# Embedding as three matmul passes over high and low parts, tokens streaming

## What was changed

The embedding is turned round. The weights are split once into a high part (rounded to fp32r) and a low part (the rest), and so is each transposed tile of x: ACT writes the high part as it did the copy before, and DVE subtracts it from PSUM for the low part. PE then does high x high, low x high and high x low, with the weights standing and both tiles' 256 tokens streaming: 18 matmuls instead of 12. The result lies with features on partitions, so ACT copies it out and PE turns it back with two transposes, behind the first group of the keys. DVE's order in a step changes: the first two subtractions stand around the first mask, the second mask now comes behind the first maximum, and the normalizing of z2 and the row sums move from the step's end to behind the maxima.

```diff
+            def take_h(m):                                  # ACT
+                act.wait_ge(proj_ready, m.count(1, 1))
+                until(act, hb_ready, m.count(1, 0))
+                act.activation(hT[:, :, :], h_ps[:, :].rearrange("p (e t) -> p e t", t=P), ACT.Copy).then_inc(hT_done, 1)
...
-            def project(m, e):
...
-                for h in range(HALVES):
-                    pe.wait_ge(xT_done, m.count(4, 2 * e + h + 1))
-                    for k in range(h * KT // 2, (h + 1) * KT // 2):
-                        mm = pe.matmul(h_ps[:, e * D:(e + 1) * D], xT[:, e, k, :], twT[:, k, :],
-                                       start=(k == 0), stop=(k == KT - 1))
+            def project(m):
...
+                def product(k, w, xs):
+                    return pe.matmul(h_ps[:, :], w[:, k, :], xs[:, k, :, :].rearrange("p e t -> p (e t)"),
+                                     start=(k == 0 and w is tw_hi and xs is xT_hi), stop=(k == KT - 1 and xs is xT_lo))
+
                 for h in range(HALVES):
+                    pe.wait_ge(xT_done, m.count(4, 2 + h + 1))
                     for k in range(h * KT // 2, (h + 1) * KT // 2):
+                        product(k, tw_hi, xT_hi)
+                for k in range(KT):
+                    product(k, tw_lo, xT_hi)
+                for h in range(HALVES):
+                    pe.wait_ge(xT_lo_done, m.count(4, 2 + h + 1))
+                    for k in range(h * KT // 2, (h + 1) * KT // 2):
+                        mm = product(k, tw_hi, xT_lo)
                 mm.then_inc(proj_ready, 1)
+
+            def turn_h(m):
+                pe.wait_ge(hT_done, m.count(1, 1))
+                until(pe, h0_done, m.count(2, 0))
+                for e in range(2):
+                    mm = pe.transpose(hb_ps[:, e * P:(e + 1) * P], hT[:, e, :], ident[:, :])
+                mm.then_inc(hb_ready, 1)
...
             def values(n, a):
                 if n.plus(2).real():
-                    pe.wait_ge(xT_done, n.count(4, a + 9))
+                    pe.wait_ge(xT_lo_done, n.count(4, a + 9))
...
             def scores(n):
                 pe.wait_ge(kq_done, n.count(4, 4))
                 until(pe, z2T_done, n.count(2, -4))
+                if n.plus(1).real():
+                    pe.wait_ge(h0_done, n.count(2, 4))
...
                     for i in range(PAIRS):                  # PE's step
                         keys(key, i)
+                        if i == 0 and emb.real():
+                            turn_h(emb)
...
             def add_bias(m, e):
                 if e == 0:
-                    dve.wait_ge(proj_ready, m.count(2, 2))
-                dve.tensor_tensor(h0[:, m.tile(e) % HALF_W, :], h_ps[:, e * D:(e + 1) * D], tok_bias[:, :],
+                    dve.wait_ge(hb_ready, m.count(1, 1))
+                dve.tensor_tensor(h0[:, m.tile(e) % HALF_W, :], hb_ps[:, e * D:(e + 1) * D], tok_bias[:, :],
                                   ALU.add).then_inc(h0_done, 1)
+
+            def split_x(m, e, h):                           # DVE
+                until(dve, proj_ready, m.count(1, 0))
+                dve.wait_ge(xT_done, m.count(4, 2 * e + h + 1))
+                k = slice(3 * h, 3 * h + 3)
+                dve.tensor_tensor(xT_lo[:, k, e, :], xT_ps[e][h][:, 0:3 * P].rearrange("p (k t) -> p k t", t=P),
+                                  xT_hi[:, k, e, :].bitcast(F32), ALU.subtract).then_inc(xT_lo_done, 1)
...
             def step(n):                                    # DVE's step
+                if emb.real():
+                    split_x(emb, 0, 0)
+                    if n.real():
+                        apply_mask(n, 0)
+                    split_x(emb, 0, 1)
+                if last.real() and n.k >= DUOS - 1:
+                    finish_z2(last)
...
                 elif n.real():
-                    apply_mask(n, 0)
+                    if not emb.real():
+                        apply_mask(n, 0)
+                    maximum(n, 0)
                     apply_mask(n, 1)
-                    maximum(n, 0)
                     maximum(n, 1)
+                if last.real() and n.k < DUOS - 1:
+                    finish_z2(last)
+                if 0 <= n.k - EARLY_SUMS < SUMS - 2:
+                    sum_row(n.k - EARLY_SUMS)
...
                 if prev.real():
                     add_attention(prev, 0)
                     add_attention(prev, 1)
                 if n.real() and not closing:
                     sum_and_invert(n, 0)
-                    sum_and_invert(n, 1)
+                if emb.real() and not n.first():
+                    split_x(emb, 1, 0)
+                    split_x(emb, 1, 1)
...
+                if n.real() and not closing:
+                    sum_and_invert(n, 1)
...
                 finish_z(n.plus(1))
-                if prev.real():
-                    finish_z2(prev)
```

More of the change, by code:

```diff
@@ L59 @@
 SUMS = GRID
+EARLY_SUMS = DUOS - 1 - (SUMS - 2)
 EARLY = 4
@@ L190, in build @@
         tok_bias = sb("tok_bias", [P, D], at=one)
-        twT = sb("twT", [P, KT, D], at=one)
+        tw_hi = sb("tw_hi", [P, KT, D], F32R, at=one)
+        tw_lo = sb("tw_lo", [P, KT, D], F32R, at=one)
         qk_hi = sb("qk_hi", [P, 2, PAIRS, D], F32R, at=one)
@@ L196, in build @@
         mask = sb("mask", [P, HEADS, IMAGES], at=one)
-        xT = sb("xT", [P, 2, KT, P], at=one)
+        xT_hi = sb("xT_hi", [P, KT, 2, P], F32R, at=one)
+        xT_lo = sb("xT_lo", [P, KT, 2, P], F32R, at=one)
+        hT = sb("hT", [P, 2, P], at=one)
         h0 = sb("h0", [P, HALF_W, D], at=one)
@@ L252, in build @@
         z_ps, z2_ps, t_ps = bank[4], bank[5], bank[6]
+        hb_ps = bank[4][:, 2 * P:4 * P]
         w_ps = [bank[5], bank[6], bank[4]]
@@ L264, in build @@
         xT_ready, xT_done = sem("xT_ready"), sem("xT_done")
-        proj_ready, h0_done = sem("proj_ready"), sem("h0_done")
+        tw_split, xT_lo_done = sem("tw_split"), sem("xT_lo_done")
+        proj_ready, hT_done, hb_ready, h0_done = sem("proj_ready"), sem("hT_done"), sem("hb_ready"), sem("h0_done")
         stats_done = [sem("stats1_done"), sem("stats2_done")]
@@ L592, in _ @@
                 act.wait_ge(prep_pe, i + 1)
-                act.activation(twT[:, 3 * i:3 * i + 3, :], bank[i][:, 0:3 * P].rearrange("p (k e) -> p k e", e=D),
+                act.activation(tw_hi[:, 3 * i:3 * i + 3, :], bank[i][:, 0:3 * P].rearrange("p (k e) -> p k e", e=D),
                                ACT.Copy).then_inc(prep_ev, 1)
@@ L612, in take_x @@
                 act.wait_ge(xT_ready, m.count(4, 2 * e + h + 1))
-                until(act, proj_ready, m.count(2, e - 1))
-                act.activation(xT[:, e, 3 * h:3 * h + 3, :], xT_ps[e][h][:, 0:3 * P].rearrange("p (k t) -> p k t", t=P),
+                until(act, proj_ready, m.count(1, 0))
+                act.activation(xT_hi[:, 3 * h:3 * h + 3, e, :], xT_ps[e][h][:, 0:3 * P].rearrange("p (k t) -> p k t", t=P),
                                ACT.Copy).then_inc(xT_done, 1)
+            def take_h(m):
+                act.wait_ge(proj_ready, m.count(1, 1))
+                until(act, hb_ready, m.count(1, 0))
+                act.activation(hT[:, :, :], h_ps[:, :].rearrange("p (e t) -> p e t", t=P), ACT.Copy).then_inc(hT_done, 1)
             def take_v(n, a):
@@ L674, in step @@
                     take_v(n, 1)
+                    if n.first():
+                        take_x(emb, 1, 0)
+                        take_x(emb, 1, 1)
                     exponent(n, 0)
@@ L679, in step @@
                     exponent(n, 1)
-                if emb.real():
+                if emb.real() and not n.first():
                     take_x(emb, 1, 0)
@@ L687, in step @@
                     take_z2(last)
+                if emb.real():
+                    take_h(emb)
                 if n.real():
@@ L800, in _ @@
                 pe.matmul(bank[3][:, :], ident[:, :], mask[:, :, :].rearrange("p h k -> p (h k)"), start=True, stop=True)
-            pe.wait_ge(prep_ev, 2)
+            pe.wait_ge(tw_split, 2)
             def turn_weights():
                 pe.wait_ge(attn_w_in, 4 * 16)
+                pe.wait_ge(h0_done, 2)
                 for k, raw in enumerate((wq_raw, wk_raw, wv_raw)):
@@ L820, in turn_x @@
                 if e == 0:
-                    until(pe, xT_done, m.count(4, h - 3))
+                    until(pe, xT_lo_done, m.count(4, h - 3))
                     until(pe, kq_done, m.count(4, h - 7))
@@ L827, in turn_x @@
                 mm.then_inc(xT_ready, 1)
-            def project(m, e):
[L831 to L834, removed]
+            def project(m):
+                until(pe, hT_done, m.count(1, 0))
+                if m.plus(-3).real():
+                    pe.wait_ge(h1_done, m.count(2, -4))
+                def product(k, w, xs):
+                    return pe.matmul(h_ps[:, :], w[:, k, :], xs[:, k, :, :].rearrange("p e t -> p (e t)"),
```

(33 more changed lines are left out.)

## The program it belongs to

```python
# x: (64, 3, 224, 224), patches of 16 x 16, so 64 x 196 tokens of 768 values; model width 128
patches = img.reshape(B, C, Hp, p, Wp, p).transpose(0, 2, 4, 1, 3, 5).reshape(B, S, C * p * p)
h = jnp.einsum('bsk,ek->bse', patches, w) + b          # the embedding
h = h + attention(layernorm(h))                        # 8 heads of 64, over the 64 images at each place
h = h + experts(layernorm(h))                          # 6 experts, mean-pooled routing
```

## Where the time went without the edit

| what | value |
|---|---|
| time, median of 3 runs | 1014.2 us (1012.75 to 1016.73) |
| the profiled execution's own time | 1011.91 us |
| its span | 1010.1 us, granted TensorE clock 0.997 |
| PE busy | 991.9 us, 98% |
| DVE busy | 713.6 us, 71% |
| ACT busy | 708.6 us, 70% |
| POOL busy | 227.4 us, 23% |
| share of the chain that ended last on PE | 95% |
| of which the embedding's matmuls (line 838) | 13% |

### One profiled run, no edit

One profiled execution on the slowest core, in us unless ns is written; L12 is line 12 of the kernel. 1 busy time (PEld: TensorE's weight loads), 2 busy tenths in 40 slices (PEclk: granted clock), 3 DMA queues, 4 the chain that ended last, 5 costly groups with the idle time before them and its releaser, 6 DMA issues.

```text
span 1010.1 us, 32976 instructions
## 1 busy us (share of the span) xinstructions
PE 991.9 (98%) x12607; PEld 936.1 (93%) x12607; DVE 713.6 (71%) x2227; ACT 708.6 (70%) x1525; POOL 227.4 (23%) x255
## 2 busy tenths in 40 slices
PE   7999999999999999999999999989999999999998
PEld 5899999999999999999999999987999999999997
DVE  2667666666766666666667777766788888888886
ACT  2666666676666667667667666775788888888885
POOL 3232333323233332223332222351000000000000
PEclk9999999999999999999999999999999999999999
DMA  9844424433441433243313330001011111111111
GB/s 172 127 85 106 85 50 85 88 80 68 88 83 36 85 70 78 50 85 74 78 43 73 81 68 13 13 12 29 17 49 38 44 48 46 33 48 48 41 39 52
DMA packets 120899, 63.36 MB, mean 63 GB/s; under 512 B 97180, under 2 KB 120505, under 8 KB 120761
## 3 DMA queue, kind: packets, MB, share of 16 engines
q1 hardware_dynamic: 120472, 60.98, 29.0%
q10 hardware_dynamic: 288, 0.46, 0.2%
HBM read 48.58 MB, written 12.85 MB: 61 GB/s over the span
## 4 chain that ended last, share of the span: by engine, by line
PE 95%; DVE 1%; ACT 1%; DMA 1%; SPq 1%; issue 0%; POOL 0%; DVEq 0%; ACTq 0%
PE bank L838 13%; PE bank L787 10%; PE bank L789 10%; PE bank L788 10%; PE bank L969 9%; PE bank L825 6%; PE s_ps L898 5%; PE bank L926 5%; PE bank L1094 4%; PE bank L911 4%; PE bank L885 3%; PE s_ps L789 2%; PE s_ps L787 2%; PE s_ps L788 2%; PE bank L886 2%; PE bank L887 2%
## 5 line engine op out<-in xcount | busy, mean ns | idle before, releaser
L730 ACT ACTIVATE g<-bank,b_col 128x392 f32<-128x392 f32 x256 | 150.6, 589 | 56.8 <-PE bank L789 45.7
L525 POOL TENSOR_TENSOR sm<-sm,smax 128x512 f32<-128x512 f32 x98 | 100.3, 1044 | 383.1 <-DVE smax L1212 383.1
L1400 DVE TENSOR_TENSOR g_lo<-g,g_hi 128x392 fp32r<-128x392 f32 x192 | 108.4, 565 | 53.4 <-ACT g_hi L738 50.7
L660 ACT ACTIVATE pT<-bank 128x512 f32<-128x512 f32 x98 | 58.3, 595 | 118.5 <-PE bank L911 118.5
L838 PE MATMUL bank<-twT,xT 128*128 128x128 f32 x1176 | 140.0, 275 | 1.3 <-ACT xT L614 1.3
L838 PEld LDWEIGHTS bank<-twT,xT 128*128 128x128 f32 x1176 | 135.4, 192 | 1.9 <-ACT xT L614 1.5
L638 ACT ACTIVATE qk<-bank 128x512 f32<-128x512 f32 x196 | 113.3, 594 | 12.8 <-PE bank L789 1.5
L532 POOL TENSOR_TENSOR pe_<-pe_,sinv 128x512 f32<-128x512 f32 x98 | 100.4, 1045 | 91.8 <-DVE sinv L1218 91.8
L787 PE MATMUL bank<-zT_hi,qk_hi 128*128 128x256 f32 x392 | 114.7, 293 | 0.9 <-DVE zT_lo L1274 0.9
L789 PE MATMUL bank<-zT_lo,qk_hi 128*128 128x256 f32 x392 | 110.7, 282 | 0.0
L788 PE MATMUL bank<-zT_hi,qk_lo 128*128 128x256 f32 x392 | 110.6, 282 | 0.0
(11 more groups left out here) (160 smaller groups left out, 2357.9 us busy)
## 6 DMA issues: line engine op xcount, KB each, us to landing
xbuf<-in_x SPq DMA_DIRECT2D x78, 448.0 KB, 5.0
h_dram<-h SPq DMA_DIRECT2D x98, 64.0 KB, 2.1
h_in<-h_dram SPq DMA_DIRECT2D x64, 98.0 KB
out<-o_sb SPq DMA_DIRECT2D x64, 98.0 KB
xbuf<-in_x SPq DMA_DIRECT2D x6, 256.0 KB, 6.9
xbuf<-in_x SPq DMA_DIRECT2D x6, 192.0 KB, 6.4
w_raw<-in_L_ffn_W SPq DMA_DIRECT2D x2, 511.5 KB
w_raw<-in_L_ffn_W SPq DMA_DIRECT2D x2, 448.0 KB
```

The lines of the kernel that those rows point to most:

```text
L525: pool.tensor_tensor(sm[:, e, :, :], sm[:, e, :, :], smax[:, e, :].unsqueeze(2).to_broadcast([P, HEADS, IMAGES]), ALU.subtract).then_inc(s ...
L730: act.activation(g[:, ring(j, s, halves, 4), :], bank[ring(j, s, halves, 3)][:, 0:PT], ACT.Gelu, bias=b1_col[:, t:t + 1]).then_inc(gelu_do ...
L1400: dve.tensor_tensor(g_lo[:, b, :], g[:, b, :], g_hi[:, b, :].bitcast(F32), ALU.subtract).then_inc(g_ready, 1)
```

## On the chip

Change in run time: +2.1%.

The changed kernel took 1035.9 us (median of 4 runs, 1033.1 to 1037.8) against 1013.5 us (median of 4) for the kernel before: ratio 1.0214, 95% interval 1.0188 to 1.0239. It is slower by 22 us.

The account below looks back on a forecast made before the run. The prediction took TensorE's instruction stream as the limit: 22 us saved over 49 duos, more than half given back waiting for the second mask, about 7 us left. It forecast 1007 us, range 993 to 1026 us.

Parts of the forecast that it names:

- TensorE sets the time unless it is made to wait: First stage: TensorE, busy 99.86 of 100 us, is the limit, so its instruction stream sets the time unless it waits.
- A net saving of 0.45 us a step: Embedding on TensorE: 2.84 us becomes 2.16, two transposes add 0.23; saves 0.45 us a duo, 22 us over 49.
- The wait for the second mask, 0.2 to 0.4 us: Turning of z: TensorE waits 0.2 to 0.4 us every step for the later second mask, losing over half the saving.
- "If nothing waits" elsewhere: Condition on TensorE's saving of 0.45 us a duo; the only wait counted in the forecast was at the second mask.
- VectorE's 2 us more fit into the step: Four subtractions of about 0.5 us add some 2 us to VectorE's 9 a duo, fitting a step of about 13.6.
- The way to the other side, 1024 us, by a late first mask: New loop delays the first mask; TensorE's waits exceed the saving by 0.2 us a duo; slower by over 0.5%: 0.28.

## Afterwards

### Why the prediction was wrong

The main cause: the change saved far less on TensorE than the embedding's own rows suggest, and made TensorE wait at two places for more than that. A step of 13.57 us became 13.79 us: the embedding went from 2.68 to 2.23 us, turning its result back cost 0.23 us, the first pass waits 0.29 us for the copy of the second tile, and the turning of z waits 0.16 us for the second mask. That is 10 us of the profiled executions' 25.7 us (the medians differ by 22 us). Stalls of TensorE that go with late packets of its instructions are about 8 us more. The start (2.6 us), longer late steps (1.3 us) and the stretch behind the steps (2.7 us, with 6.8 us more at half clock) make up nearly all of the rest.

- **TensorE sets the time unless it is made to wait.** Right for the plain steps. With both waits taken away (the second tile without its high product) and seven more instructions a step, the plain step took 13.33 us, less than before, although VectorE still did all the subtractions.
- **A net saving of 0.45 us a step.** This is the step that failed first. It took the record of 24 matmuls, 2.84 us, as their cost. That record ends later than TensorE is free for the next work: from the embedding's start to the next operation's start it was 2.68 us. Three passes took 2.23 us, start to start, where 2.16 were forecast. The two transposes cost the 0.23 us that were forecast, so 0.22 us was left; the whole saving was 11 us over the stage, not 22.
- **The wait for the second mask, 0.2 to 0.4 us.** The place was right, and the size was 0.16 us. The rows it was taken from gave as little: both masks done at 413.66 us, 1.14 us more work ahead, z turned at 414.66 us, which leaves 0.14 us. And it is not worth its size: with both masks put ahead of the maxima the wait vanished, but the plain step fell by 0.07 us only (1033.1 us in all, not clear of the changed kernel's 1035.9 us), since the later maximum delayed the exponentials, these ScalarE's copy of x, and that the embedding.
- **"If nothing waits" elsewhere.** The larger wait was put at nothing, and it decides the sign: 0.22 us saved and 0.16 us lost would have left a step shorter by 0.06 us. Before, the twelve matmuls began with the first tile, whose copy was long done, and the second tile's copy hid behind them. With both tiles streaming past one standing weight, the first matmul needs both copies, and waits 0.29 us more than before. Letting the first pass read the first tile alone brought 11 us, 1024.8 us; that kernel leaves out a part of the second tile's result, and no run tried an order that computes all of it.
- **VectorE's 2 us more fit into the step.** In a plain step VectorE's busy time grew from 9.12 to 11.79 us, by 2.7 us: four subtractions of 0.54 us, and a slower normalizing of z2 (below). It fit there, and no longer did in the last quarter, where each step also sums a row for 1.07 us. Before, such steps cost nothing; in the changed kernel they take 13.95 instead of 13.79 us, and 14.24 us with the row sums back at their old place. With both masks first, the first pass on one tile and seven more instructions they take 14.12 against 13.33 us.
- **The way to the other side, 1024 us, by a late first mask.** The side was right; the mechanism was not the one: in a plain step the first mask starts 1.22 us after the scores begin, before 1.23 us.

The stalls were in no one's account. They stand at instructions 7 times 256 apart, and come where the packet with the next instructions lands late: at the mixing TensorE stalled in the nine steps in which it landed 12.4 us or more after the start of the values, and not in the two in which it landed by 10.9 us. With seven more instructions a step they moved to places 8 times 256 apart. Why a packet lands late was not settled.

### What to carry to other kernels

Cost a run of matmuls from its start to the start of what follows, not by the busy time of its group: here the difference, 0.16 us a step, was a third of the expected saving. When operands change roles, look again at what the *first* instruction needs: streaming two tiles past one weight joins two waits that were apart. On a full engine behind which others are packed in order, moving one wait away can return part of it elsewhere, as 0.10 of 0.16 us did here, so try the edits together as well as singly. Where an engine stands still without a releaser, look when the packets of its instruction queue land.

### What the runs showed of the hardware

An operation of VectorE took up to three times as long beside GpSimd. All 128x128 normalizings of z and z2 in a stretch of each kernel (minimum/median/maximum ns), before and then changed:

```profile
L1168 DVE TENSOR_SCALAR z<-h,moments,rstd x88: 339/343/349, 205.8 to 492.9; 128x128 f32<-128x128 f32 x88
```

```profile
L1215 DVE TENSOR_SCALAR z<-h,moments,rstd x87: 337/344/1072, 199.7 to 499.2; 128x128 f32<-128x128 f32 x87
```

At the step's end, where GpSimd is idle, two of them take 0.60 us; behind the maxima they take 1.32 us, while GpSimd subtracts a maximum:

```profile
424.45 0.60 DVE L1215 TENSOR_SCALAR z<-h,moments,rstd 128x128 f32<-128x128 f32 x2
...
428.95 1.32 DVE L1215 TENSOR_SCALAR z<-h,moments,rstd 128x128 f32<-128x128 f32 x2
429.11 1.07 POOL L531 TENSOR_TENSOR sm<-sm,smax 128x512 f32<-128x512 f32 x1 [0.27 <-DVE smax L1259]
```

From 100 to 650 us of the changed kernel, the 80 normalizings that ran with GpSimd idle took 339 to 348 ns; the 78 that ran beside it took 336 to 1072 ns, with a median of 0.70 us. VectorE's maxima beside GpSimd were not slowed (0.69 against 0.68 us). The longest normalizing, 1.07 us, is as long as GpSimd's instruction. That is how the group's mean in the page came to 512 ns. With both masks ahead of the maxima the two take 1.70 us, 1.1 us more than at the step's end, which is as much as the row sum that the late steps had no room for; no run put the normalizing of z2 back. The Trainium skill, page "GPSIMD Engine Reference", section Specifications, says that GpSimd's SBUF interfaces are shared with VectorE, with contention for VectorE's instructions in a 2-port mode or with two SBUF inputs; the trace agrees that there is contention, with 0.34 against up to 1.07 us, but does not tell the mode.

TensorE stood still for 0.5 to 1.0 us at some boundaries of its instruction stream. The instruction queue moved 94 packets of 1.54 MB in all, 16.4 KB each, and 7 of them for 1792 instructions. The Trainium skill, page "Runtime: NRT & Kernel Launch", section Instruction fetch mechanics, says that instructions come in blocks of 16 KiB, 256 instructions, and that crossing a boundary is mostly hidden. The size agrees with the packets, and the distance between the stalls is a multiple of 256 instructions. Hidden it was at most boundaries: over steps 2 to 45, 16 of 77 showed a stall, each where the packet landed late.
